# Four-layer transformer kernel: the group and batch loops of three attention layers written out

### Which function is being tuned?

```python
h = _layernorm(x, axis=-1) * (1 + ca) + sa
# layer 2, 16 heads of 64
q, k, v = jnp.split(h @ W_qkv, 3, axis=-1)
score = jnp.einsum('bihd,bjhd->bijh', q, k) / D ** 0.5
wmat = jax.nn.softmax(score * mask + 1e+30 * (mask - 1.0), axis=2)
out = jnp.einsum('bijh,bjhd->bihd', wmat, v).reshape(b, l, H * D) @ W_out
# layer 3: the same with Wq, Wk, Wv, Wo and 4 key/value heads for 16 query heads
x = x + ga * out
```

### What does the change do?

`over_batches` in both attention functions becomes two ordinary Python loops, so that the program holds each group of each batch as straight code and every count in a wait is a constant: 32 group bodies for each engine in layers 2 and 3, where there were 12 (two batch bodies with 4 single groups and one pair), and 16 in layer 0, where there were 8. The order of the work on each engine stays as it was. The loops of the DMA queue (`sp`) and of GpSimd stay.

```diff
@@ -297,21 +297,12 @@
         def over_batches(start, group, finish, eng):
-            def batch(b, next_b):
-                n = b * groups
-                group(n, 0, 0, True, False, None)
-                group(n + 1, 1, 1, False, False, None)
-                with eng.Fori(1, groups // 2 - 1) as pair:
-                    for side in (0, 1):
-                        group(n + (pair * 2 + side), pair * 2 + side, side, False, False, None)
-                group(n + (groups - 2), groups - 2, 0, False, False, next_b)
-                group(n + (groups - 1), groups - 1, 1, False, True, next_b)
+            start()
+            for b in range(B):
+                next_b = b + 1 if b + 1 < B else None
+                for g in range(groups):
+                    group(b * groups + g, g, g % 2, g == 0, g == groups - 1, next_b if g >= groups - 2 else None)
                 finish(b, next_b)
-
-            start()
-            with eng.Fori(0, B - 1) as b:
-                batch(b, b + 1)
-            batch(B - 1, None)
 
@@ -773,16 +764,12 @@
         def over_batches(start, group, finish, eng):
-            def batch(b, next_b):
-                n = b * G
+            start()
+            for b in range(B):
+                next_b = b + 1 if b + 1 < B else None
                 for g in range(G):
-                    group(n + g, g, g % 2, g == 0, g == G - 1, next_b if g >= G - 2 else None)
+                    group(b * G + g, g, g % 2, g == 0, g == G - 1, next_b if g >= G - 2 else None)
                 finish(b, next_b)
-
-            start()
-            with eng.Fori(0, B - 1) as b:
-                batch(b, b + 1)
-            batch(B - 1, None)
```

### Where does the old version spend its time?

How to read it: one execution, slowest core, us unless ns; L and a number is a source line. 1 busy time by engine, 2 the same in 40 slices (tenths; PEclk the granted TensorE clock), 3 DMA queues, 4 the chain that set the end, 5 groups by cost and what they waited for, 6 DMA issues and landing times. The chain is left out here.

```text
span 4631.6 us, 94470 instructions
## 1 busy us (share of the span) xinstructions
PE 4135.4 (89%) x31130; PEld 2724.9 (59%) x31130; DVE 2718.7 (59%) x9169; ACT 2653.5 (57%) x5899; POOL 284.6 (6%) x328
## 2 busy tenths in 40 slices
PE   6989989887965699997999999999759999999997
PEld 4555655655743466764666666666536566666665
DVE  5656666654444311114766767677687767677666
ACT  1767777782341133334766757677327757577674
POOL 1111111110031000000000000000120000000000
PEclk7999999998987799998999999999879999999998
DMA  2000000001000000000000000000000000000000
GB/s 71 2 2 2 2 2 2 2 2 47 1 1 0 1 1 0 0 0 22 6 8 7 6 7 8 6 7 6 1 4 8 6 7 7 5 8 6 6 7 19
DMA packets 22140, 35.10 MB, mean 8 GB/s; under 512 B 4313, under 2 KB 18530, under 8 KB 21218
## 3 DMA queue, kind: packets, MB, share of 16 engines
q1 hardware_dynamic: 21730, 29.94, 2.1%
HBM read 27.84 MB, written 2.10 MB: 6 GB/s over the span
## 5 line engine op out<-in xcount | busy, mean ns | idle before, releaser
L580 ACT COPY pT_L<-ps_t 128x512 f32<-128x512 f32 (+1 forms) x1280 | 644.0, 546 | 670.3 <-PE ps_t L379 663.3
L572 ACT ACTIVATE sc_L<-sc_L,low_L 128x128 f32<-128x128 f32 (+7 forms) x1024 | 796.5, 780 | 25.9 <-DVE low_L L479 21.8
L379 PE MATMUL ps_t<-ident,sc_L 128*128 128x128 f32 x4608 | 661.5, 280 | 31.2 <-DVE sc_L L489 21.5
L379 PEld LDWEIGHTS ps_t<-ident,sc_L 128*128 128x128 f32 x4608 | 509.5, 141 | 283.7 <-issue 184.4
L368 PE MATMUL ps_s<-kT_L,qT_L 64*128 64x512 f32 (+3 forms) x3072 | 647.0, 523 | 2.5 <-issue 1.7
L394 PE MATMUL ps_o<-pT_L,vv_L 128*64 128x256 f32 (+1 forms) x5120 | 554.5, 363 | 5.0 <-DVE oT_L L493 5.0
L489 DVE TENSOR_SCALAR sc_L<-sc_L,rinv_L 128x128 f32<-128x128 f32 (+7 forms) x1024 | 486.1, 517 | 18.3
L394 PEld LDWEIGHTS ps_o<-pT_L,vv_L 128*64 128x64 f32 x5120 | 347.9, 137 | 235.2 <-issue 63.6
L1168 PEld LDWEIGHTS ps_o<-f_w,hid_F 128*128 128x128 f32 x3328 | 393.2, 192 | 64.7 <-issue 59.3
L368 PEld LDWEIGHTS ps_s<-kT_L,qT_L 64*128 64x128 f32 x3072 | 249.7, 186 | 300.5 <-issue 174.4
L473 DVE TENSOR_SCALAR_CACHE_REDUCE sc_L<-ps_s 128x512 f32<-128x512 f32 x512 | 332.4, 687 | 146.2 <-PE ps_s L368 146.1
(11 more groups left out here) (330 smaller groups left out, 5283.5 us busy)
## 6 DMA issues: line engine op xcount, KB each, us to landing
wbuf_L<-in_wqkv SPq DMA_DIRECT2D x64, 192.0 KB, 2.3
f_w<-in_f_w SPq DMA_DIRECT2D x2, 2304.0 KB, 10.7
f_w<-in_f_w SPq DMA_DIRECT2D x2, 1024.0 KB, 7.1
out_x<-x SPq DMA_DIRECT2D x4, 512.0 KB, 3.2
wmod<-in_wmod SPq DMA_DIRECT2D x1, 1536.0 KB, 6.7
w_out<-in_w_out SPq DMA_DIRECT2D x2, 512.0 KB, 4.4
cos<-in_cos SPq DMA_DIRECT2D x1, 512.0 KB, 5.2
sin<-in_sin SPq DMA_DIRECT2D x1, 512.0 KB, 6.3
```

Source lines behind the costliest of these rows:

```text
L379: mm = nc.tensor.transpose(TURNED[c % 2][:, (q * H + h) * P:(q * H + h + 1) * P], t.sc[:, i % SLOTS, h, (k + q) * P:(k + q + 1) * P], t.id ...
L572: nc.scalar.activation(t.sc[:, i % SLOTS, h, 0:w], t.sc[:, i % SLOTS, h, 0:w], ACT.Exp, bias=t.low[:, r:r + 1], scale=-1.0, accum_out=t.rs ...
L580: nc.scalar.copy(t.pT[:, i // 2 % 2, k * H:(k + m) * H, (i % 2) * P:(i % 2 + 1) * P], TURNED[c % 2][:, 0:m * H * P].rearrange("p (j c) -> ...
```

### How long did it take before?

| | us |
|---|---|
| median of 3 runs | 4636.08 |
| lowest, highest | 4635.05, 4640.13 |
| profiled execution, own time | 4633.44 |
| profiled execution, span | 4631.6 |
| layer 0 attention, from about | 140 to 1063 |
| layer 2 attention, from about | 2155 to 3293 |
| layer 3 attention, from about | 3449 to 4587 |
| TensorE busy in layer 2's attention | 1107 of 1138 |

### What was predicted before the run?

TensorE was taken as the bound (busy 1107 of 1138 us in layer 2's attention); removing six jumps saves 9.8 + 9.8 + 8.9 = 28.5 us, so 4636.1 - 28.5 = 4607.6 us. Predicted 4607.5 us, between 4599 and 4620 us.

### What happened to the run time?

The kernel now needs 0.97% less time.

| | us |
|---|---|
| median after, of 4 runs | 4590.04 (4586.89 to 4591.71) |
| median before, of 4 runs beside them | 4635.57 |
| ratio after to before | 0.9903, 95% interval 0.9891 to 0.9915 |
| profiled execution after, own time; span | 4591.49; 4589.4 |

The account below looks back on a forecast made before the run.

Parts of the forecast that it names:

- time is lost only at the batch loop's jumps: Layers 2, 3 and 0: removing all six jumps back saves 9.8 + 9.8 + 8.9 us; inside a batch nothing.
- The reference: Layer 2, batch 2 to 3, straight code: the step takes 49.40 us; jumps exceed it by 5.44 and 4.37 us.
- TensorE works slower after a jump: Layer 0: 230 matmuls in 30 us after a jump, clock 0.83, against 270 at 1.00; 4.4 us, twice 8.9 us.
- the loss is TensorE's idle time at its own jump: Batch loop's jump back: TensorE idles 1.57 us on issue in layer 2 and 2.63 us in layer 0.
- register arithmetic is hidden inside a batch: Inside a batch, no gain: layer 2's group step takes 32.97 us with registers, 32.96 us with constants.
- layer 2's rows: Layer 2's fixed group step: 32.97 us in batch 1 with registers, 32.96 us in batch 3 with constants.
- the term for the inside of layer 0's batches: Layer 0, inside a batch: nothing expected, as register arithmetic was held to be hidden behind matmuls.
- written-out code might starve: Layers 2 and 3: 48 added group bodies at 1.6 us each lose 77 us, giving 4684 us; slower had chance 0.03.

Follow-up runs that it names:

- all eight kernels: The kernel before (4635.57 us), the changed kernel (4590.04 us) and the six follow-up kernels, measured from 4592.97 to 4632.61 us.
- the one with loops that run once: Against the kernel before: all engines written out, pair loop too, but batches 0 to 2 each in a loop running once; 4592.97 us, ratio 0.9909.

### Why was the prediction wrong, and what the change removes?

The forecast was 4607.5 us, 28.5 us saved; the kernel took 4590.04 us, 45.5 us less than before (ratio 0.9903, 0.9891 to 0.9915). The main cause of the gain is that the jump back at the end of a batch is gone, six times in all: the engine that jumps starts nothing for 2.5 to 4 us while its instructions are brought in, and VectorE's jump, the last of the three, stands on the path. Writing out VectorE alone gave 20.5 us, TensorE alone 3 us. Each change of batch with a jump costs 4.6 to 5.8 us, more than the hole itself, since TensorE's clock is at its lower level for a while after it. The second cause is register arithmetic in the hand-offs of layer 0, which the forecast put at nothing.

**That time is lost only at the batch loop's jumps, 9.8 us in layer 2, 9.8 in layer 3 and 8.9 in layer 0.** As for the jumps, the place was right and the sum nearly so. From one batch to the next a fixed step of layer 2 took 54.84 and 53.77 us and now takes 49.05 us, 10.5 us saved; whole batches of layers 2 and 3 got 10.7 and 10.2 us shorter; over layer 0's two changes of batch it is 10.8 us (72.73 to 67.05, and 72.38 to 67.25 us). Together 31.7 us where 28.5 us were forecast. The reference was the change into the last batch, 49.40 us; in the changed kernel that one takes 49.05 us too.

**That TensorE works slower after a jump.** Right, and it is a third to a half of what a jump costs. At the first change of batch in layer 2, 2.9 of the 5.8 us are idle time of TensorE; the other 2.9 us are the same 354 matmuls, 50.03 us busy against 47.11 us, at a mean granted clock of 0.94 against 1.00 (6.8 us of the step were at 0.50). At the second it is 2.9 and 1.8 us, at 0.97. With VectorE alone written out both changes of layer 2 ran at 1.00 and took 50.94 and 51.10 us: with the shorter wait the slow stretch was gone too. In layer 3 one of the two still ran at 0.97 and took 52.39 us, the other 50.95 us at 1.00. Over the whole kernel TensorE was busy for 15.6 us less.

**That the loss is TensorE's idle time at its own jump.** Here a right number had the wrong cause. TensorE's branch does take 3.3 to 3.6 us. But with TensorE alone written out the kernel took 4632.61 us, 3 us less than before and within the scatter, and TensorE waited 3.47 us for VectorE where it had idled 1.57 us on issue. With VectorE alone written out it took 4615.10 us, 20.5 us less, and with TensorE and ScalarE written out and VectorE's loops kept 4627.33 us, 6.7 us less. VectorE reaches its branch about 3 us after TensorE reaches its own (2443.2 against 2440.2 us in layer 2), since it first adds the last tile of the residual; its next instruction comes 2.8 us later, and the next scaled tile, which TensorE needs, comes after that. The jumps overlap, so their costs do not add: TensorE's 3.4 us show only once VectorE's 2.8 us are gone (283.8 us a batch in layer 2 with VectorE alone, 281.8 us with all). The row on which this hangs was in the trace of the kernel before, as VectorE's 3.04 us of idle time; the profile puts them down to ScalarE, which had long been done.

**Why the jump takes so long.** The batch loop's bodies have about 810 (layer 0) and 880 (layers 2 and 3) recorded instructions on VectorE, 850 and 700 on ScalarE, and 5500 and 3270 on TensorE, with its weight loads and matmuls counted each, and the body of the inner loop over pairs of groups once. Their jumps take 2.8 to 3.15, 2.5 to 2.8 and 3.4 to 4.0 us. The pair loop's bodies have 274, 234 and 1007, and in the kernel before their jumps take 0.3 us on each engine. When the pair loop was put back into the changed kernel (4601.20 us), the same body of 274 on VectorE took 0.3 us in batches 0 and 2 and 2.8 to 3.35 us in batches 1 and 3; TensorE's step there was 35.74 us against 32.97 us. So the length of the body decides, together with where it lies in the program. The instruction queues show what happens: in the 2.8 us after VectorE's branch no instruction packet starts at any of the 12 short jumps of the two kernels, and one or two start at each of the 10 long ones. The Trainium skill, "Runtime: NRT & Kernel Launch", section "Instruction fetch mechanics", states that the instruction memory of an engine holds 512 instructions (2048 on TensorE) in blocks of 256, that prefetch is purely sequential, and that a taken branch to a target outside the present two blocks has to fetch it before the engine goes on. The traces agree as far as they go: the long jumps have their instruction packets, TensorE's 1007 records were never long, nor were ScalarE's 234, and by that page a body of 274 would touch two blocks or three by where it starts. That it is the block boundary was not tried by moving a loop.

**That register arithmetic is hidden inside a batch.** Right for layers 2 and 3: 32.97 us from group to group with register counts, with constants, and in the changed kernel, and with loop and register counts put back a batch still took 281.81 us. Wrong for layer 0, to which the sentence was carried over from layer 2's rows. There TensorE is not the only bound: it was busy for 212 of 237 us in a batch, and waited for VectorE's and ScalarE's tiles. The kernel before already took 56.50 us for a group with register counts and 55.31 us for one with constants. Batches 1 and 2 of layer 0 got 4.7 and 4.6 us shorter inside, without their edges, and batch 0, which follows no jump, 1.4 us: 10.7 us in all. This is the step of the forecast that failed, the term for the inside of layer 0's batches, put at nothing. That register counts cost time without any jump is seen in batch 0, where two group steps of 56.45 and 56.56 us became 55.67 and 55.68 us. By engine, the group step falls from 56.50 us by 0.04 us with TensorE alone written out, by 0.44 us with ScalarE and by 0.76 us with VectorE alone; all together give 1.20 us. ScalarE's copies were no closer to each other where it was busy (0.47 to 0.48 us from one to the next in both). What went are the register operations in the waits, 32 to 47 ns each and 37 to 99 ns for a fused one; that they cost by standing between the wait that ends and the instruction that it holds back is argued, not shown by a run.

**What of the 10.7 us is the clock.** Of the 4.7 us inside batch 1 of layer 0, 2.1 us are two group steps, and 2.5 us lie in the step that carries the next batch's layer norm. That step goes with TensorE's granted clock. The first and second of these steps in the kernel before, then in the changed one:

```profile
229.84:288.26 58.42, 52.66 (x640) 34.01 (x636) 37.69 (x130) 44.82 (x105) 8.76 (x13) 1.00 0.01 2
474.11:534.20 60.09, 54.29 (x640) 34.86 (x636) 37.71 (x130) 44.84 (x105) 8.77 (x13) 0.97 0.01 2
```

```profile
228.46:287.17 58.71, 53.64 (x640) 34.69 (x636) 37.61 (x130) 44.86 (x105) 8.79 (x13) 0.97 0.01 2
465.20:522.76 57.56, 52.07 (x640) 34.05 (x636) 37.60 (x130) 44.91 (x105) 8.77 (x13) 1.00 0.01 2
```

Over all eight kernels, the 12 such steps at a clock of 1.00 take 57.2 to 58.4 us and the 12 at 0.97 take 58.6 to 60.1 us. At the same clock the changed kernel's is 0.9 to 1.4 us shorter, about what a group step gains. The kernel before had two of its three at 0.97, the changed one had one, the one with loops that run once all three; that this share comes from the change is not shown. An estimate from these steps: about 2 of the 10.7 us are this clock and about 9 us the register arithmetic.

**What stays open.** A kernel with register counts and no jump in every batch was not run: a loop that runs once has its counts turned into constants when the program is built. The medians differ by 45.5 us, the two traced executions by 42.2 us; the 3 us between are within the scatter of the runs.

**That written-out code might starve.** The forecast's way to end slower, 1.6 us for each of 48 added group bodies and 4684 us in all, did not come: no step of layers 2 and 3 is longer than before, and the instruction bytes brought in even fell a little, from 5.15 to 5.01 MB.

### What carries over to other kernels?

Look at every engine that jumps back, not only at the busiest one: here the jump that was reached last and fed the next round was the one that cost, and the profile put the hole behind its branch down to another engine. Look for instruction packets in that hole. The jump back over a body of 274 instructions on VectorE took about 3 us at some places of the program and 0.3 us at others; over 700 on ScalarE it took 2.5 us and over 3270 on TensorE 3.4 us or more each time, over 1007 on TensorE 0.3 us. The clock after the hole added up to 2.9 us in layer 2; write such a long loop out where a turn is short against that, or let the jump fall where the engine would idle anyway, as ScalarE's did here. Compare steps only at the same granted clock. Judge register counts stage by stage: they were hidden where one engine was saturated, and cost 1.2 us of a 56 us group where three engines hand tiles to each other.

### What did the runs show of the hardware?

A taken branch after which instruction packets came in took 2.5 to 4 us on TensorE, VectorE and ScalarE, one after which none came 0.2 to 0.3 us; TensorE's record has the stall in it (3344 ns), those of VectorE and ScalarE have not (60 and 45 ns). The Trainium skill, "Advanced Engine Details and Errata", section "Control Flow Timing", gives about 108 ns for a compare-and-branch; here it was 34 to 74 ns by the records of VectorE and ScalarE and 0.23 to 0.33 us from a short jump to the next instruction of the loop, so the measured ones decide. The same loop body of 274 instructions on VectorE took 0.3 us at four turns and 2.8 to 3.35 us at four others, by its place in the program alone. After holes of 3.3 us in TensorE's work the granted clock was at its lower level, 0.50, for 3.4 to 6.8 us in layers 2 and 3.
